# Gate and up matmuls of a tile in turn, pass by pass

### What does this kernel compute?

```python
def _gemma_mlp(x, gate_w, up_w, down_w):
    g = jnp.einsum('bsh,hi->bsi', x, gate_w)
    u = jnp.einsum('bsh,hi->bsi', x, up_w)
    return jnp.einsum('bsi,ih->bsh', jax.nn.gelu(g, approximate=True) * u, down_w)
...
out = out + _gemma_mlp(x, shared_gate, shared_up, shared_down)
...
return hidden_states + 0.3 * out
```

### What does the change do?

In each tile the gate product no longer runs whole before the up product: the two take turns, pass by pass, with the same moving operand and different PSUM banks. All waits now stand ahead of the first pass: for both weight pieces, for gelu of tile n-2 and for h of tile n-2. The number of matmuls, their shapes and the order of passes within a product are the same.

```diff
-                for part, ready, free in ((0, gate_done, gelu_done), (1, up_done, h_done)):
-                    if n < IT and n % 2 == 0:
-                        pe.wait_ge(w_split, PIECES * (CHUNKS * (STEPS * b + j) + c) + part + 1)
-                    pe.wait_ge(free, done + 1)
-                    product(turn[:, 2 * s + part, :],
-                            [(w_hi[:, c, part * KH + k, i * P:(i + 1) * P],
-                              w_lo[:, c, part * KH + k, i * P:(i + 1) * P],
-                              xT_hi[:, t, k, :], xT_lo[:, t, k, :]) for k in range(KH)],
-                            True, True).then_inc(ready, 1)
+                if n < IT and n % 2 == 0:
+                    pe.wait_ge(w_split, PIECES * (CHUNKS * (STEPS * b + j) + c) + 2)
+                pe.wait_ge(gelu_done, done + 1)
+                pe.wait_ge(h_done, done + 1)
+                passes = [(w, x, k) for k in range(KH)
+                          for w, x in ((w_lo, xT_hi), (w_hi, xT_lo), (w_hi, xT_hi))]
+                for p, (w, x, k) in enumerate(passes):
+                    for part, ready in ((0, gate_done), (1, up_done)):
+                        ins = pe.matmul(turn[:, 2 * s + part, :], w[:, c, part * KH + k, i * P:(i + 1) * P],
+                                        x[:, t, k, :], start=p == 0, stop=p == len(passes) - 1,
+                                        skip_group_check=True)
+                        if p == len(passes) - 1:
+                            ins.then_inc(ready, 1)
```

### What does the profiler show before the change?

One profiled execution on the slowest core, in us unless ns is written; L12 is line 12 of the kernel. 1 busy time (PEld: TensorE's weight loads), 2 busy tenths in 40 slices (PEclk: granted clock), 3 DMA queues, 4 the chain that ended last, 5 costly groups with the idle time before them and its releaser, 6 DMA issues.

```text
span 469.4 us, 6303 instructions
## 1 busy us (share of the span) xinstructions
PE 462.6 (99%) x2108; PEld 381.7 (81%) x2108; DVE 290.4 (62%) x486; ACT 137.1 (29%) x224; POOL 22.0 (5%) x31
## 2 busy tenths in 40 slices
PE   8999999999999999999999999999999999999997
PEld 5778888888888888888888888888888888888886
DVE  4994465744467646689459544766445574556864
ACT  5521125211132213445252112432112421143331
POOL 3720000000000000000022000000000000000000
PEclk9999999999999999999999999999999999999999
DMA  7940013240024200340022100242000000003002
GB/s 257 280 136 2 0 39 96 84 140 0 0 68 125 77 1 0 90 119 19 0 91 70 65 0 0 68 133 67 0 0 0 0 1 0 0 0 90 1 0 89
DMA packets 27506, 25.90 MB, mean 55 GB/s; under 512 B 3297, under 2 KB 26849, under 8 KB 27489
## 3 DMA queue, kind: packets, MB, share of 16 engines
q1 hardware_dynamic: 24896, 23.08, 16.0%
q10 hardware_dynamic: 2320, 2.11, 1.3%
q0 software_dynamic: 272, 0.53, 0.3%
HBM read 23.61 MB, written 2.10 MB: 55 GB/s over the span
## 4 chain that ended last, share of the span: by engine, by line
PE 95%; DVE 2%; DMA 1%; SPq 0%; issue 0%; ACT 0%; DVEq 0%
PE turn L605 61%; PE acc L605 33%; DMA w_raw<-in_L_cond_shared_up_dram 1%; PE acc L656 1%; DVE w_lo L427 1%; PE acc L691 0%; DVE h_lo L454 0%; DVE xT_lo L434 0%; SPq L231 0%; DVE h_hi L452 0%; DVE xb L592 0%; PE acc L732 0%; DVE h L447 0%; ACT w_hi L319 0%; SPq L227 0%
## 5 line engine op out<-in xcount | busy, mean ns | idle before, releaser
L447 DVE SCALAR_TENSOR_TENSOR h<-act,gain,turn 128x512 f32<-128x512 f32 x96 | 71.6, 746 | 132.0 <-PE turn L605 123.4
L605 PE MATMUL turn<-xT_hi,w_lo 128*128 128x512 f32 x384 | 149.8, 390 | 0.0
L605 PE MATMUL turn<-xT_hi,w_hi 128*128 128x512 f32 x384 | 149.4, 389 | 0.0
L605 PE MATMUL turn<-xT_lo,w_hi 128*128 128x512 f32 x384 | 149.4, 389 | 0.0
L336 ACT ACTIVATE act<-turn 128x512 f32<-128x512 f32 x96 | 57.2, 598 | 269.6 <-PE turn L605 269.6
L605 PEld LDWEIGHTS turn<-xT_hi,w_lo 128*128 128x128 f32 x384 | 72.1, 188 | 15.3 <-issue 0.3
L605 PEld LDWEIGHTS turn<-xT_lo,w_hi 128*128 128x128 f32 x384 | 72.1, 188 | 14.9
L605 PEld LDWEIGHTS turn<-xT_hi,w_hi 128*128 128x128 f32 x384 | 72.1, 188 | 14.8
L605 PE MATMUL acc<-h_hi,w_lo 128*128 128x512 f32 x192 | 75.6, 394 | 1.0 <-DVE h_lo L454 1.0
L605 PE MATMUL acc<-h_hi,w_hi 128*128 128x512 f32 x192 | 74.8, 389 | 0.0
L605 PE MATMUL acc<-h_lo,w_hi 128*128 128x512 f32 x192 | 74.7, 389 | 0.0
(11 more groups left out here) (98 smaller groups left out, 265.9 us busy)
## 6 DMA issues: line engine op xcount, KB each, us to landing
w_raw<-n_L_cond_skill_gate_dram SPq DMA_DIRECT2D x16, 256.0 KB, 3.0
w_raw<-in_L_cond_skill_up_dram SPq DMA_DIRECT2D x16, 256.0 KB, 3.5
w_raw<-n_L_cond_skill_down_dram SPq DMA_DIRECT2D x16, 256.0 KB, 3.6
x_raw<-in_x_dram SPq DMA_DIRECT2D x4, 512.0 KB, 5.6
w_raw<-_L_cond_shared_gate_dram SPq DMA_DIRECT2D x8, 256.0 KB, 4.1
w_raw<-in_L_cond_shared_up_dram SPq DMA_DIRECT2D x8, 256.0 KB, 5.0
w_raw<-_L_cond_shared_down_dram SPq DMA_DIRECT2D x8, 256.0 KB, 5.2
f_raw<-in_L_ffn_W_dram SPq DMA_DIRECT2D x4, 512.0 KB, 4.1
```

The source lines that it names most:

```text
L447: ve.scalar_tensor_tensor(h32[:, s, :], act[:, s, :], gain[:, bass.ds(b * STEPS + j, 1)], turn[:, 2 * s + 1, :], ALU.mult, ALU.mult).then_ ...
L605: ins = pe.matmul(o, l, r, start=start and i == 0, stop=stop and i == len(passes) - 1, skip_group_check=True)
```

### What were the times without the change?

| | before |
|---|---|
| device time, median | 471.32 us |
| span of the profiled execution | 469.4 us |
| the profiled execution's own time | not recorded beside its span |
| TensorE matmuls (PE) | 462.6 us busy, 99%, 2108 matmuls |
| weight loads (PEld) | 381.7 us busy, 81%, 2108 loads |
| VectorE (DVE) | 290.4 us busy, 62% |
| ScalarE (ACT) | 137.1 us busy, 29% |
| granted TensorE clock | 1.000 of full speed |
| chain that ended last | PE 95%, of it gate and up (`turn`) 61%, down (`acc`) 33% |
| waits of PE for another engine or a DMA | 1.2, 1.1 and 1.0 us, all in the start |

### Did it help?

The edit hardly moved the run time (+0.4%).

The change makes the kernel slower: 473.71 us median (472.97 to 474.69, 16 runs) against 472.19 us (470.88 to 473.12, 16 runs), ratio 1.004 with a 95% interval of 1.0029 to 1.0051, that is 1.4 to 2.4 us. The executions of the kernel before and of the change lie in two groups some 1.2 us apart each, so a median depends on how many fell in each; the interval, the lowest times (472.97 against 470.88, 2.1 us apart) and the traces carry the comparison. The profiled execution after the change took 473.1 us, with a span of 471.3 us against 469.4.

A forecast was written before the change was run, and what follows sets the result against it. TensorE was taken to bound the kernel, busy 462.6 of 469.4 us. No gain per pass, 0.1 us lost at the kernel's start and 0.1 to 0.2 at batch ends: 471.3 + 0.3 = 471.6 us, range 470.6 to 472.8.

The forecast's parts named there:

- likeliest case: Whole kernel: time within 0.3% of the kernel before, chance 0.78, against faster 0.08 and slower 0.14.
- A pass costs the same in turns: Gate and up passes on TensorE: alternating banks with a shared moving operand gains nothing, 0.23 against 0.22 us a step; priced at zero.
- The later gelu stays hidden: Gate ends 1.13 us later, h starts some 0.4 us later; hidden except 0.1 to 0.2 us at the two batches' ends.
- The earlier wait for h stays hidden: Gate's start, waiting for h of two tiles ago: 24 steps, 5.4 us, cover about 1.5 us for gelu and h.
- Only the third tile (tile 2) would wait at the first start: Kernel's start: third tile waits for the first h until 16.35 us, runs to 19.07 against 18.96 before; 0.1 us lost.
- Nothing for the start of the second batch: Second batch's start: the sum gave it no term, only 0.1 us at the kernel's start and 0.1 to 0.2 at batch ends.
- The strongest way to slower: Both starts and both ends of the batches: later gelu exposes its 1.13 us, 4.5 us, for 475.8 us; slower had chance 0.14.

### Why was the prediction wrong?

The main cause first: with gate and up in turn, gate has to wait for what only up needed: that VectorE has made h of two tiles ago, which reads the up bank. In most tiles h is ready long before. In the first tiles of a batch it is not, and TensorE, which used to fill that time with six gate passes, stands still: about 1.1 to 1.3 us at tile 4 of the first batch and 0.5 to 0.6 us at tile 2 of the second, in the traces in which the wait shows by itself. In the trace of the change the last down product starts 1.77 us late. The kernel before, with that one wait for h added to gate in tiles 2 and 4 of each step and nothing else changed, took 0.37% longer (0.24 to 0.50), and the change with only those tiles put back took 0.09% longer (-0.05 to 0.23).

The prediction was 471.6 us, in a range of 470.6 to 472.8; the measured median was 473.71 us. Its likeliest case was no difference beyond 0.3%, and the measured one is 0.40% (0.29 to 0.51). Of the 2.1 us between forecast and median, 0.9 us are no fault of the reasoning: the forecast stood on three runs of the kernel before with a median of 471.32 us, and sixteen have 472.19. The rest is the loss, forecast as 0.3 us and measured as 1.4 to 2.4.

- *A pass costs the same in turns.* Right. A pair of gate and up takes 0.45 us, and a tile takes 4.08 us before and after. The trace of before already held the answer in the down product, where neighbours change the bank and share the moving operand at the same distance.
- *The later gelu stays hidden, but for 0.1 to 0.2 us at the ends of the batches.* Right, in size too. With the old order and all the new waits, where gelu comes as early as before, the kernel took as long as with the turns (1.0040 of the kernel before, as the change). At the two batch ends the delay grew by 0.08 and 0.07 us with the turns, 0.15 us in all, and by nothing with the old order.
- *The earlier wait for h stays hidden, since 5.4 us lie between the end of a tile and the start of the one two later, against 1.5 us for gelu and h.* This is the step that failed. Both numbers hold in the steady part only, and the one that counts is when VectorE gets to h. In the kernel before it is behind at the first start: three splits of weights, which stand ahead of the h of tile 2, took 3.5 us there (1.17 us each, where the mean of the run is 0.71), one h_lo took 1.66 us (mean 0.72), and the h of tile 2 ended at 25.77 us, though the last up pass of that tile had ended at 18.13. Gate of tile 4 had started at 24.64 and up at 26.00: at up there was a slack of 0.23 us, at gate 1.13 us too little, and about that was lost.
- *Only the third tile (tile 2) would wait at the first start, for 0.1 us.* The size was about right for that tile: at full clock the first down product came 0.17 and 0.25 us later in two traces with the new waits. But two tiles on, VectorE had fallen further behind, and the prediction did not follow the start that far.
- *Nothing for the start of the second batch.* The sum has a term for the first start and one for the two ends, and none for this. It cost 0.5 us: ScalarE, which had stores to issue and a table to load, ran the first gelu at 245.12 us, and gate of tile 2 waited for the h behind it. With tile 2 alone put back that start cost nothing.

The strongest way to slower that the prediction named, 475.8 us from a later gelu exposed at the starts and ends of both batches, had the starts right and the mechanism wrong. Nor was the clock the cause, although in the profiled execution of the change the first passes ran at 1.2 GHz, the first down product was 1.55 us late, and by that delay TensorE came to tile 4 after h and hardly waited. With TensorE kept busy during the load of x, the clock was 2.4 GHz from the first gate pass and the first down product came 1.4 us earlier, and the time was the same, 473.73 us: TensorE then waited at tile 4 for the same h.

Why VectorE is behind there was only read, not tried. In program order three splits of weights stand ahead of the h of tile 2, and they are slow: VectorE's subtractions of two operands in SBUF (h_lo and w_lo) take 1.1 to 1.7 us while GpSimd splits a weight and then adds x and the bias (8.0 us, from 18.5 us on), and 0.7 us after that. The Trainium skill, SBUF — State Buffer, section "SBUF: two separate sides", says that GpSimd and VectorE share a pair of ports, and that a VectorE instruction with two SBUF inputs is blocked while a GpSimd instruction that reads SBUF holds it. The rows here agree with that in kind, with 1.17 us for 0.71. The DMA queues do not explain it: in the kernel before they moved nothing from 22 to 23 us, amid those slow splits, while from 32 to 33 us they moved 299 GB/s and an h_lo took 0.69 us, with GpSimd idle.

### What carries over to other kernels?

When two products are merged, each takes over the waits of the other: ask for each bank who releases it and when, and look at every start of a loop, not only at the steady tiles. Slack is read from the rows as the time at which the released instruction starts less the time at which its releaser ends; a product that seems to do nothing special may be what fills the time until a slower engine has caught up. And a delay seen early in a trace is not yet a loss: follow it to the next point at which TensorE would have waited anyway.

### What did the runs show that was not expected?

The granted clock in the first 15 us differs from one execution to the next: with the change it was 1.2 GHz from 8 to 14.4 us in one trace, with the old order and the new waits it was 2.4 GHz throughout. In the three traces where it fell, TensorE had waited for x some 1.1 to 1.4 us twice; in another it waited 0.9 and 1.1 us and the clock stayed at 2.4 GHz. What decides is not shown. The first down product was 1.55 us late with the change and 0.25 us with the old order and the new waits. At tile 4 little was left of that: in all six kernels where gate waits there for h, it started between 25.80 and 26.09 us, whatever the clock had been.
